# Adding an edge's two fetched rows on VectorE before one TensorE transpose, in a fused graph network and mixture-of-experts kernel

**Trace summary.** One profiled execution on the slowest core, in us unless ns is written; L12 is line 12 of the kernel. 1 busy time (PEld: TensorE's weight loads), 2 busy tenths in 40 slices (PEclk: granted clock), 3 DMA queues, 4 the chain that ended last, 5 costly groups with the idle time before them and its releaser, 6 DMA issues.

```text
span 631.9 us, 7057 instructions
## 1 busy us (share of the span) xinstructions
PE 527.4 (83%) x2545; PEld 427.4 (68%) x2545; DVE 444.3 (70%) x647; ACT 369.1 (58%) x378; POOL 266.7 (42%) x197
## 2 busy tenths in 40 slices
PE   4776736496998988988989998998898759999995
PEld 3545525374776876867877776787787548788884
DVE  7977501537879679768867876976959386857665
ACT  1725202555978778778778779778876442244230
POOL 3317365835655755855755764653032310000001
PEclk9886676797999999989989998999999976999999
DMA  8801064423233233322422422420600682467220
GB/s 254 216 0 35 17 198 139 136 60 116 67 87 113 70 101 96 108 85 73 120 80 66 133 66 67 128 72 0 216 2 0 193 275 83 150 217 231 69 66 34
DMA packets 38862, 66.98 MB, mean 106 GB/s; under 512 B 11252, under 2 KB 19704, under 8 KB 38840
## 3 DMA queue, kind: packets, MB, share of 16 engines
q0 software_dynamic: 10240, 33.56, 17.8%
q1 hardware_dynamic: 28600, 33.13, 17.1%
HBM read 65.11 MB, written 1.57 MB: 106 GB/s over the span
## 4 chain that ended last, share of the span: by engine, by line
PE 34%; DVE 29%; ACT 17%; issue 12%; POOL 5%; DMA 2%; DVEq 1%; SPq 0%; ACTq 0%; POOLq 0%
PE pc L865 7%; PE pg L1019 7%; DVE ohd L1145 5%; DVE pre L1262 4%; ACT t L572 4%; ACT t L574 4%; PE pb L995 4%; ACT t L570 4%; PE pa L995 3%; POOL edge_rows L437 3%; DVE m_lo L1253 3%; PE pg L877 3%; ACT h_hi L581 3%; DVE t L1226 3%; DVE t L1236 3%
## 5 line engine op out<-in xcount | busy, mean ns | idle before, releaser
L429 POOL TENSOR_TENSOR h_lo<-t,h_hi 128x1024 fp32r<-128x1024 f32 x32 | 77.1, 2414 | 113.4 <-ACT h_hi L581 113.1
L865 PE MATMUL pc<-w_hi,h_hi 128*128 128x512 f32 x232 | 95.1, 410 | 8.8 <-POOL h_lo L429 7.4
L437 POOL DMA_INDIRECT edge_rows<-xs_rows,idx_rows x64 | 82.9, 1296 | 42.7 <-issue 16.8
L865 PE MATMUL pc<-w_lo,h_hi 128*128 128x512 f32 x232 | 92.9, 401 | 0.0
L865 PE MATMUL pc<-w_hi,h_lo 128*128 128x512 f32 x232 | 92.4, 398 | 0.0
L1236 DVE SCALAR_TENSOR_TENSOR t<-t,pre 128x1024 f32<-128x1024 f32 x32 | 40.4, 1262 | 66.5 <-ACT t L574 66.5
L877 PE MATMUL pg<-m_hi,ohd 128*128 128x512 f32 x128 | 54.7, 427 | 26.4 <-DVE m_lo L1253 26.4
L572 ACT ACTIVATE t<-t 128x1024 f32<-128x1024 f32 x64 | 67.5, 1055 | 13.2 <-DVE t L1230 12.2
L574 ACT ACTIVATE t<-t 128x1024 f32<-128x1024 f32 x64 | 67.9, 1061 | 2.0
L437 POOL DMA_INDIRECT edge_rows<-xd_rows,idx_rows x64 | 61.6, 962 | 17.4 <-issue 16.5
L550 ACT ACTIVATE t<-pre 128x1024 f32<-128x1024 f32 x32 | 33.9, 1058 | 59.2 <-DVE pre L1262 59.2
(11 more groups left out here) (274 smaller groups left out, 1184.0 us busy)
## 6 DMA issues: line engine op xcount, KB each, us to landing
fw_raw<-in_L_ffn_W_dram SPq DMA_DIRECT2D x16, 1024.0 KB, 7.1
w_sb<-in_L_gnn_W_dram SPq DMA_DIRECT2D x2, 2048.0 KB, 10.5
ea_raw<-in_edge_attr_dram SPq DMA_DIRECT2D x4, 512.0 KB, 7.5
fb_rows<-in_L_ffn_b_dram SPq DMA_DIRECT2D x8, 256.0 KB, 6.0
w_sb<-in_L_gnn_weight_dram SPq DMA_DIRECT2D x1, 1024.0 KB, 8.4
w_raw<-in_L_gnn_W_dram SPq DMA_DIRECT2D x1, 1024.0 KB, 8.0
edge_rows<-xs_rows,idx_rows POOLq DMA_INDIRECT x64, 3.7
edge_rows<-xd_rows,idx_rows POOLq DMA_INDIRECT x64, 3.5
```

The source lines that it names most:

```text
L429: pool.tensor_tensor(h_lo[:, s % 2, 2 * half:2 * half + 2, :], t1[:, half], h_hi[:, s % 2, 2 * half:2 * half + 2, :].bitcast(F32), ALU.sub ...
L437: pool.indirect_dma_start(edge_rows[:, s % 2, which, t, :], None, (xs_rows, xd_rows)[which][:, :], bass.IndirectOffsetOnAxis(idx_rows[:, w ...
L865: last = pe.matmul(dest[:, j, :], a[:, parity, k, at], b[:, k, :], start=n == 0, stop=n == 3 * DC - 1)
```

**Starting point.**

| what | before |
|---|---|
| time of the profiled execution | 633.71 us |
| span of the profile | 631.9 us |
| TensorE matmul busy | 527.4 us, 83% of the span |
| VectorE busy | 444.3 us, 70% |
| ScalarE busy | 369.1 us, 58% |
| GpSimd busy | 266.7 us, 42% |
| chain of work that ended last, by engine | TensorE 34%, VectorE 29%, ScalarE 17%, issue 12%, GpSimd 5%, DMA 2% |
| from 160 to 460 us, VectorE waited for ScalarE's last exponential (L574) | 59.4 us in 25 waits |
| from 160 to 460 us, TensorE waited for `m_lo` ahead of `sum_messages` | 24.0 us in 13 waits |
| eight transposes of one chunk in `layer1` (L843) | 1.03 us |
| `cap2` of half 0 (L1226), from one step to the next | 228.82, 251.63, 274.45, 297.80 us |

**Computes.**

```python
def mish(v): return v * jnp.tanh(jax.nn.softplus(v))
edge_feat = jnp.concatenate([x[src], x[dst], edge_attr], axis=-1)   # edge_attr: 8192 x 64
h = mish(edge_feat @ W1 + b1)                                       # 8192 x 512
messages = mish(h @ W2 + b2)                                        # 8192 x 512
agg = jax.ops.segment_sum(messages, dst, num_segments=x.shape[0])   # 256 x 512
u = mish(jnp.concatenate([x, agg], axis=-1) @ W3 + b3)
out = u @ W4 + b4
y = x + out                                                         # then a layer norm
```

**Patch.** VectorE adds the target rows to the source rows, in place, by two instructions of 128x1024 (`sum_rows`), and `layer1` transposes the sum: 16 transposes in a step in place of 32. GpSimd writes both low halves of h ahead of the fetches of the target rows (in the first step, behind both fetches). VectorE writes the one-hots of the targets between `cap2(s, 0)` and `finish2(s, 0)`, no longer behind `with_bias(s, 1)`, and the sum behind them.

```diff
@@ GpSimd
             for s in range(NS):
                 if s + 2 < NS:
                     gather(s + 2, 0)
+                if s == 0:
+                    gather(s + 2, 1)
                 low1(s, 0)
-                if s + 2 < NS:
+                low1(s, 1)
+                if 0 < s < NS - 2:
                     gather(s + 2, 1)
-                low1(s, 1)
@@ TensorE, layer1
-                        pe.wait_ge(both_rows[parity], 16 * TPS * (s - parity) + 32 * TPS)
-                    for which in range(2):
-                        for t in range(TPS):
-                            last = pe.matmul(dest[:, t * P:(t + 1) * P], edge_rows[:, parity, which, t, cols], ident[:, :], start=False,
-                                             stop=which == 1 and t == TPS - 1, is_transpose=True)
+                        pe.wait_ge(rows_summed, s + 1)
+                    for t in range(TPS):
+                        last = pe.matmul(dest[:, t * P:(t + 1) * P], edge_rows[:, parity, 0, t, cols], ident[:, :], start=False,
+                                         stop=t == TPS - 1, is_transpose=True)
@@ VectorE
+            def sum_rows(s, parity):
+                dve.wait_ge(both_rows[parity], 16 * TPS * (s - parity) + 32 * TPS)
+                for h in range(2):
+                    at = slice(2 * h, 2 * h + 2)
+                    last = dve.tensor_tensor(edge_rows[:, parity, 0, at, :], edge_rows[:, parity, 0, at, :], edge_rows[:, parity, 1, at, :], ALU.add)
+                last.then_inc(rows_summed, 1)
+
@@ VectorE, step
                 finish1(s + 1, 1)
                 cap2(s, 0)
+                dst_onehots(s, parity, at in ("first", "second"))
+                if at not in ("first", "no layer 1 after"):
+                    sum_rows(s + 2, parity)
                 if at in ("first", "second"):
                     with_bias(s, 1, first)
                 finish2(s, 0)
                 if at not in ("first", "second"):
                     with_bias(s, 1)
-                dst_onehots(s, parity, at in ("first", "second"))
                 cap2(s, 1)
                 low2(s, 0)
                 if at != "no layer 1 after":
                     cap1(s + 2, 0)
                 finish2(s, 1)
 
+            sum_rows(0, 0)
+            sum_rows(1, 1)
             dve.wait_ge(ld_b2, 16)
@@
             cap1(1, 0)
+            sum_rows(2, 0)
             step(0, 0, "first")
```

More of the change, by code:

```diff
@@ L266, in gnn_ffn_stack @@
         both_rows = (sem("both_rows_even"), sem("both_rows_odd"))
+        rows_summed = sem("rows_summed")
         l1 = {k: sem("l1_" + k) for k in ("psum", "exp", "cap", "square", "ln", "r", "y", "hi", "lo")}
```

**Outcome.** Change in run time: +3.6%.

The changed kernel takes 655.15 us (median of 4 runs, 653.87 to 655.51), the kernel before 632.35 us beside it (630.29 to 633.84). The ratio is 1.0359, with a 95% interval of 1.0326 to 1.0392: slower by 3.6%, or about 23 us.

A forecast was written before the change was run, and what follows sets the result against it. VectorE, held up by GpSimd's low halves, was taken to bound the loop. Up to 2.6 us more a step, taken as 2.2 over 12 or 13 steps, gave 28 us, with the fill near zero: 660 us, between 640 and 669.

The forecast's parts named there:

- The transposes are not on the path: Edge-step loop: TensorE waits for `m_lo`, so the 16 transposes removed, about 2.1 us a step, are not what counts.
- ScalarE's order as the price: ScalarE in the loop: `m_hi` and `exp1`, about 1 us each, delay the square from near 11.9 to near 14.5 us.
- the end of the additions: VectorE, from the start of `cap2(s, 0)`: low halves until 5.8, other one-hots 0.9, two additions 2.4, end at 9.1 us.
- The fill of the loop: Before the steady steps: two additions come ahead of the first transposes, half the transposes go; net effect near zero.
- The other side: VectorE goes first, low halves wait: one-hots and additions end at 4.4 us, kernel about 616 us; faster, chance 0.12.

**Why the prediction was right, and where its sizes were off.**

- **Main cause.** The prediction had VectorE stand still while GpSimd writes the low halves of h, and the change put both of them, the one-hots and the additions into one gap of VectorE, the one between `cap2` and `finish2` of half 0. That is the cause of the measured 23 us. VectorE has 4.33 us idle there. The low halves took 4.9 and held it for 4.3 of them (the one-hots stood for 5.43 us, and take 1.13 alone), the one-hots themselves 1.1 and the additions 2.3, so 7.7 us came into 4.33, and the product behind the gap began 8.24 us after `cap2`, 3.2 us later than before. Three runs show it. With the low halves cut to 8 of 512 columns the changed kernel took 614.2 us and the kernel before 612.5 us, so the loss of 22.8 us shrank to 1.7. With the additions cut to 8 of 512 columns, and both low halves left in the gap, it took 624.1 us. With both low halves moved into the gap and no additions or one-hots beside them, the kernel before took 610.2 us. The gap takes either, and not both. The moved one-hots were not run alone, so their part is not shown; the changed kernel with short additions, where they still stand in the gap, stays 13.8 us above that last run.
- **TensorE's clock is not the cause.** From 160 to 440 us its granted clock was 0.94 in the changed kernel and 0.98 before. But in the loop of the changed kernel VectorE never waited for the product of `layer2` (before, four times, 2.5 us in all), so the slower matmuls held nothing up.
- **The transposes are not on the path: right for the steady steps.** With half of them left out of the kernel before, and nothing else changed, it took 633.7 against 632.2 us, although TensorE's busy time fell by 19.6 us. In the steps TensorE's waits for the low halves of h and of the messages took up most of it. In the fill, where the prediction set them against the additions, they are on the path: without half of them the third step began 4.0 us earlier. Twelve steps gave 3.8 us of that back. VectorE's waits for the product of `layer2` are 2.8 us of these (5.3 us in eight steps, 2.5 us in four before): in the step looked at, TensorE's granted clock was 0.50 for 3.35 us behind its longer wait, with 0.63 us a matmul in place of 0.39.
- **ScalarE's order as the price: right.** The prediction let the exponential of the second half start late and `m_hi` and the next exponential push the square. In the trace they follow after 0.97 and 0.95 us, and the square right behind them.
- **Where a size was off: the end of the additions.** It was put at 9.1 us after the start of `cap2` and came at 8.2 (263.36 + 2.35 less 257.39 is 8.3 to the end of the record, 8.24 to the next instruction). Three one-hots (0.9 us) had been placed behind both low halves; in the trace the last one-hot ends 0.15 us after them, so nearly all of that work was done before the second low half ended. So the exponential started at 10.7 us and not 11.5, the square at 13.6 and not 14.5, and a step got 1.6 us longer, where 2.6 was the sum and 2.2 was taken.
- **Why 655 and not 660.** Twelve steps gave 19.0 us and one more 2.6, where 28 had been taken for all. The fill of the loop was forecast at near zero and was -1.2 us, and what follows the loop gave 1.0.
- **The other side**, VectorE going first and the low halves waiting, with about 616 us, didn't occur: the pair of low halves took 4.89 us, against 4.77 us for a pair beside which only one product came due, and the one-hots beside it 5.43 us against 1.13. Its sum put the end of one-hots and additions at 4.4 us after the start of `cap2`, where its terms (0.7, 1.1, 2.4) give 4.2; with the low halves cut short they ended at 4.0 and the changed kernel took 614.2 us.
- **What the prediction didn't see** is that the change joins a large gain with a larger loss. Writing both low halves ahead of the fetches is by itself worth 22 us (610.2 against 632.2 us). The additions, the moved one-hots and the halved transposes take back 45 us (655.2 less 610.2). The trace before had it in sight: late in the loop, where no fetches are left, GpSimd writes both low halves back to back anyway, the one-hots take 1.13 us, and that step is 21.97 us long, against 22.87 us in the mean of the others. What this left out is the fill, where the new order gained 10.8 us more: the target rows' fetches no longer stood behind a low half (from the first fetch of the third step to the transposes that wait for them it was 12.8 us in place of 15.1), and TensorE no longer waited 5.1 us for a low half behind four fetches.
- **Putting the second low half back behind the fetches** in the changed kernel gave 645.8 us, 9.4 of the 22.8 us back. It leaves the gap, but then holds the cap of the other half, which took 2.63 us in place of 0.69. VectorE paid in both places outside the gap that were seen: 1.9 us at that cap, and 2.7 at the one-hots in the kernel before (3.84 us in place of 1.13).

The Trainium skill, page "SBUF — State Buffer", section "Who interferes with whom", says that VectorE and GpSimd share a pair of ports, that an instruction of VectorE with two SBUF inputs contends with one of GpSimd's that reads SBUF, and that one in a two-port mode contends with GpSimd too, where the one that comes second is blocked fully. The traces agree that one stands while the other works: the four one-hots went from 1.13 to 5.43 us beside 4.89 us of low halves, and a product with two SBUF inputs that began 0.7 us before their end took 1.81 in place of 1.23 us.

**What to carry to other kernels.**

An engine's gap is a budget, and work of another engine that holds it counts against it as its own does: add up both before filling one, here 4.3 us of standstill and 1.1 and 2.3 us of work into 4.33 us of idle time. Look for what stands in an engine's way outside its gaps and move that in first; it was worth more (22 us) than the matmuls that the change was able to save (nothing in all). Where a change joins several moves, run each alone, since a gain can hide in a loss.

**What the runs showed of the hardware.**

- The standstill goes both ways. With low halves of 16 columns a partition, GpSimd's instruction took 0.22 us with VectorE idle and 2.15 us where VectorE had just begun its two additions (265.77 to 268.12 us; GpSimd's record runs from 266.05 to 268.20). It waited for both additions, and not only for the one under way.
- Among one-hots it got in earlier: whole low halves beside four queued one-hots started without such a delay and VectorE waited. What tells the two cases apart was not tried.
- GpSimd's fetch instructions, 0.95 us at their shortest, took up to 1.97 us beside VectorE's additions and products in the changed kernel; the mean of those for the target rows rose from 962 to 1390 ns. It cost nothing in the steady steps, where no addition waited for a fetch; the two that did, 24.0 us in all, stood in the fill.
- With half of the transposes left out TensorE waited longer, and its granted clock was 0.50 (1.2 GHz) for 3.35 us behind a wait of 2.95 us, then 1.00 again. In the kernel before it stayed at 1.00 behind a wait of 2.15 us (249.29 us) and was lower, 0.68 from 270.5 to 274.5 us, around the next one of 2.20 us (272.18 us). So work taken from an engine off the path can make a step longer: 23.18 against 22.87 us in the mean.
